# A tile-pipelined attention and expert-lookup layer on 8 cores: a new order of the first three tiles, of the weight loads and of the first selection, and a rewritten second norm

**Trace summary.** How to read it: one execution, slowest core, us unless ns; L and a number is a source line. 1 busy time by engine, 2 the same in 40 slices (tenths; PEclk the granted TensorE clock), 3 DMA queues, 4 the chain that set the end, 5 groups by cost and what they waited for, 6 DMA issues and landing times.

```text
span 3495.9 us, 30943 instructions; the slowest of 8 cores (3481.1 to 3495.9 us)
## 1 busy us (share of the span) xinstructions
PE 1648.8 (47%) x7920; PEld 715.4 (20%) x7920; DVE 2101.4 (60%) x5165; ACT 801.4 (23%) x1266; POOL 1166.3 (33%) x1034
## 2 busy tenths in 40 slices
PE   4454454445545454454535545344554445445323
PEld 1222121212212122121212212121221212212100
DVE  1457567574666757567575656757566675756644
ACT  2232131312213131231313214131231313223000
POOL 0123333333333333333333333333333333334332
PEclk8666676666666676676666666666666666667555
DMA  9399999999999999999999999999999999999999
GB/s 174 52 178 170 181 171 170 180 168 179 169 177 174 170 179 169 182 169 167 181 169 182 169 182 170 167 183 168 182 170 179 175 170 178 168 180 171 172 169 158
DMA packets 165115, 596.29 MB, mean 171 GB/s; under 512 B 18000, under 2 KB 20176, under 8 KB 164944
## 3 DMA queue, kind: packets, MB, share of 16 engines
q0 software_dynamic: 154720, 550.57, 96.9%
q1 hardware_dynamic: 10224, 43.75, 3.6%
HBM read 1123.78 MB, written 20.97 MB: 327 GB/s over the span
## 4 chain that ended last, share of the span: by engine, by line
DMA 54%; PE 17%; issue 13%; DVE 12%; ACT 3%; POOL 2%; DVEq 0%; POOLq 0%; ACTq 0%; SPq 0%
DMA ring<-expt,fi 52%; PE psA L328 7%; PE psU L474 6%; DVE diagb L719 2%; DVE ring L709 2%; POOL ring L302 2%; PE psT L321 1%; ACT tb L502 1%; DMA wqkv<-wqkvT 1%; PE psT L409 1%; PE psA L399 1%; DVE ti L656 1%; PE psA L386 1%; DVE pk L675 1%; DVE xnb L624 1%
## 5 line engine op out<-in xcount | busy, mean ns | idle before, releaser
L709 DVE SCALAR_TENSOR_TENSOR ring<-ring,xnb 128x1024 bf16<-128x1024 bf16 x1024 | 1247.4, 1223 | 1151.0 <-DMA ring<-expt,fi 1149.3
L302 POOL DMA_INDIRECT ring<-expt,fi x1024 | 1160.4, 1133 | 2307.7 <-PE psU L474 1975.8
L474 PE MATMUL psU<-ring,diagb 128*128 128x512 bf16 x2048 | 840.3, 533 | 974.8 <-DVE diagb L719 918.2
L474 PEld LDWEIGHTS psU<-ring,diagb 128*128 128x128 bf16 x2048 | 219.2, 122 | 1253.5 <-issue 1198.2
L565 ACT ACTIVATE hg<-hd 128x4 f32<-128x4 f32 x256 | 52.6, 205 | 1438.4 <-DVE ring L709 1434.1
L719 DVE TENSOR_SCALAR diagb<-identb,hg,wall 128x128 bf16<-128x128 bf16 x1024 | 252.3, 319 | 0.5 <-ACT hg L565 0.5
L328 PE MATMUL psA<-wqkv,tb 128*128 128x512 bf16 x832 | 239.0, 441 | 14.6 <-DMA wqkv<-wqkvT 9.8
L386 PE MATMUL psA<-kring,r 64*128 64x384 bf16 x256 | 113.8, 444 | 270.3 <-DMA skr<-skd 195.8
L541 ACT ACTIVATE expb<-psA,nmax 128x384 bf16<-128x384 f32 x256 | 142.0, 579 | 238.3 <-DVE nmax L628 209.9
L565 ACT ACT_TABLE_LOAD x105 | 134.7, 1283 | 170.1 <-DVE ring L709 167.9
L321 PE MATMUL psT<-identb,nat 128*128 128x128 bf16 x800 | 70.8, 240 | 197.2 <-DVE nat L617 121.3
(11 more groups left out here) (68 smaller groups left out, 1498.7 us busy)
## 6 DMA issues: line engine op xcount, KB each, us to landing
ring<-expt,fi POOLq DMA_INDIRECT x1024
skd<-stg SPq DMA_DIRECT2D x16, 768.0 KB
skr<-skd SPq DMA_DIRECT2D x16, 768.0 KB, 11.4
xb<-xh SPq DMA_DIRECT2D x18, 512.0 KB, 15.8
out<-xb SPq DMA_DIRECT2D x16, 512.0 KB, 10.5
wqkv<-wqkvT POOLq DMA_DIRECT2D x3, 2048.0 KB, 35.6
wq<-wqT POOLq DMA_DIRECT2D x1, 4096.0 KB, 88.0
wout<-woutT POOLq DMA_DIRECT2D x1, 2048.0 KB, 59.6
```

Source lines behind the costliest of these rows:

```text
L302: e.indirect_dma_start(out=slot(u), out_offset=None, in_=expt[:, :], in_offset=IndirectOffsetOnAxis(ap=fi32[:, c:c + 1], axis=0),).then_in ...
L474: m = e.matmul(psU[:, 512 * half:512 * (half + 1)], diagb[:, d:d + 128], slot(i)[:, 1024 + 512 * half:1024 + 512 * (half + 1)], start=(s = ...
L709: e.scalar_tensor_tensor(out=dn, in0=dn, scalar=1.0, in1=xnb[:, D * (k % 2):D * (k % 2 + 1)], op0=AO.mult, op1=AO.mult, accum_out=hd[:, c: ...
```

**Timings so far.**

| what | before |
| --- | --- |
| time, median of 3 runs | 3498.15 us |
| the profiled execution: its time | 3497.66 us |
| the profiled execution: span of the slowest core (core 1) | 3495.9 us |
| span of the other cores | 3481.1 to 3493.8 us |
| busy, TensorE matmul / VectorE / ScalarE / GpSimd | 1648.8 / 2101.4 / 801.4 / 1166.3 us |
| chain that ended last: share of DMA | 54% |
| gather queue (software_dynamic): share of 16 DMA engines | 96.9% |

**Task.**

```python
x = L0_attn_x                                   # (4, 4096, 1024) f32
x = x + attn(layernorm(x), w_qkv, w_out, rel_emb)
xn = rmsnorm(layernorm(x), norm_w)
q = (xn @ w_q.T).reshape(b, t, 8, 2, 128)
s1, i1 = top_k(q[..., 0, :] . keys[:, :, 0, :], 8)     # 256 keys per side and head
s2, i2 = top_k(q[..., 1, :] . keys[:, :, 1, :], 8)
fs, pk = top_k(s1[..., :, None] + s2[..., None, :], 8) # 8 of the 64 sums
fi = take_along_axis(i1[..., :, None] * 256 + i2[..., None, :], pk)
hidden = gelu(einsum(xn, expert_down[fi])) * relu(fs)
out = x + einsum(hidden, expert_up[fi])
```

**Change tried.** The plan gets a first part of its own: tile 2 is loaded, normed and projected to queries first and its skew started, and the keys and values of tiles 2, 0 and 1 follow. The intermediate tiles of tiles 0 and 1 lie in the ring's slots. Of the weights the query part is loaded first, and the expert query weights come in two halves with the keys between them. The first query tile's selection comes in parts of 1, 3 and 4 heads. In the second norm the statistics of each half stand right behind that half's residual addition, and the subtraction and the product with the weight come ahead of the scaling. The rest of the diff (semaphore counts, operand shapes) follows from that.

```diff
+def sel_parts(n):
+
+    return [(0, 1), (1, 3), (4, 4)] if n == 0 else [(0, 4), (4, 4)]
+
+
+def parts_before(n):
+    return sum(len(sel_parts(m)) for m in range(n))
...
+    def first_steps():
+
+
+        a = [("st", 2, 1, None), ("ln1", 2, 0, None), ("tx", 2, 0, "T0"), ("st", 0, 1, None),
+             ("ln1", 0, 0, None), ("q", 2, 0, "A0"), ("q", 2, 1, "A1"), ("tx", 0, 0, "T1"),
+             ("st", 1, 1, None), ("ln1", 1, 0, None), ("qt", 2, 0, "T0"), ("tx", 1, 0, "T1"),
+             ("qe", 2, 0, "A2"), ("qe", 2, 1, "A3"), ("qe", 2, 2, "A0"), ("qe", 2, 3, "A1"),
+             ("skew", 2, 0, None)]
+        for j, t in enumerate((2, 0, 1)):
+            a += [("k", t, 0, f"A{(2 * j + 2) % 4}"), ("k", t, 1, f"A{(2 * j + 3) % 4}")]
+        a += [("kt", 2, 0, "T0"), ("kt", 0, 0, "T1"), ("kt", 1, 0, "T0")]
+        for j, t in enumerate((2, 0, 1)):
+            a += [("v", t, 0, f"A{2 * j % 4}"), ("v", t, 1, f"A{(2 * j + 1) % 4}")]
+        for kind, t, i, bank in a:
+            put(kind, t, i, bank)
...
-            a += [(4, "k", 0, "A0"), (4, "k", 1, "A1"), (4, "v", 0, "A2"), (4, "v", 1, "A0"),
-                  (3, "kt", 0, "T1"), (0, "x", 0, None)]
-            return a
-        a += [(4, "q", 0, "A0"), (4, "q", 1, "A1"), (4, "k", 0, "A2"), (3, "qt", 0, "T1"),
-              (1.5, "qe", 0, "A0"), (1.5, "qe", 1, "A1"), (4, "k", 1, "A2"),
-              (1.5, "qe", 2, "A0"), (1.5, "qe", 3, "A1"), (0, "skew", 0, None),
-              (4, "v", 0, "A2"), (3, "kt", 0, "T0"), (4, "v", 1, "A0"), (10, "gap", 0, None)]
+        a = []
+        if t > 2:
+            a += [(3, "st", 1, None), (2, "ln1", 0, None), (2, "tx", 0, "T0"),
...
-              (4, "ln2", 0, None),
+              (3, "ln2", 0, None),
               (3, "tn", 0, "T0"), (4, "fq", 0, "A2"), (4, "fq", 1, "A3"), (4, "fq", 2, "A0"),
-              (3, "ft", 0, "T1"), (4, "fq", 3, "A1"), (2.5, "sim", 0, "A2"), (2.5, "sim", 1, "A3"),
-              (3, "ft", 1, "T0"), (2.5, "sim", 2, "A0"), (2.5, "sim", 3, "A1"), (5, "sel", 0, None),
-              (2.5, "sim", 4, "A2"), (2.5, "sim", 5, "A3"), (2.5, "sim", 6, "A0"),
-              (2.5, "sim", 7, "A1"), (5, "sel", 1, None)]
+              (3, "ft", 0, "T1"), (4, "fq", 3, "A1")]
+        for h in range(8):
+            if h == 2:
+                a.append((3, "ft", 1, "T0"))
+            a.append((2.5, "sim", h, f"A{(h + 2) % 4}"))
+            for i, (h0, nh) in enumerate(sel_parts(t - 2)):
+                if h == h0 + nh - 1:
+                    a.append((3 + nh / 2, "sel", i, None))
...
-    for t in range(NQT + 2):
+    first_steps()
+    for t in range(2, NQT + 2):
...
+    def nat_x(t):
+        return ring[:, 3072 * t:3072 * t + 1024] if t < 2 else nat[:, 0:1024]
+
+    def nat_k(t):
+        return ring[:, 3072 * t + 2048:3072 * t + 3072] if t < 2 else nat[:, 1024:2048]
+
+    def tb_x(t):
+        return ring[:, 3072 * t + 1024:3072 * t + 2048] if t < 2 else tb[:, :]
...
-        e.dma_start(out=xtile(0), in_=xh[0:128, :]).then_inc(s_x[0], 16)
+        e.dma_start(out=xtile(2), in_=xh[256:384, :]).then_inc(s_x[2], 16)
         e.dma_start(out=identb[:, :], in_=identd).then_inc(s_const, 16)
         e.dma_start(out=relf[:, :], in_=relTd).then_inc(s_relf, 16)
-        e.dma_start(out=xtile(1), in_=xh[128:256, :]).then_inc(s_x[1], 16)
+        for t in range(2):
+            e.dma_start(out=xtile(t), in_=xh[128 * t:128 * (t + 1), :]).then_inc(s_x[t], 16)
...
-        for part, s in ((1, s_wk), (2, s_wv), (0, s_wqq)):
+        for part, s in ((0, s_wqq), (1, s_wk), (2, s_wv)):
...
-        e.dma_start(out=wq.rearrange("p (c o) -> p c o", o=2048),
-                    in_=wqT.rearrange("(c p) o -> p c o", p=128)).then_inc(s_wq, 16)
-        e.dma_start(out=keys.rearrange("p (c o) -> p c o", o=256),
-                    in_=keysTd.rearrange("(c p) o -> p c o", p=128)).then_inc(s_keys, 16)
+        for half in range(2):
+            e.dma_start(out=wq.rearrange("p (c o) -> p c o", o=2048)[:, :, 1024 * half:1024 * (half + 1)],
+                        in_=wqT.rearrange("(c p) o -> p c o", p=128)[:, :, 1024 * half:1024 * (half + 1)]
+                        ).then_inc(s_wq[half], 16)
+            if half == 0:
+                e.dma_start(out=keys.rearrange("p (c o) -> p c o", o=256),
+                            in_=keysTd.rearrange("(c p) o -> p c o", p=128)).then_inc(s_keys, 16)
...
-            if s % 32 == 0:
-                e.wait_ge(s_fi, 2 * k + s // 32 + 1)
+            for i, (h0, _) in enumerate(sel_parts(k)):
+                if s == 8 * h0:
+                    e.wait_ge(s_fi, parts_before(k) + i + 1)
...
-                    free_after("kt", t, 0)
-                    free_after("v", t, 0)
-                    free_after("v", t, 1)
+                    for tt in ((0, 1, 2) if t == 2 else (t,)):
+                        free_after("kt", tt, 0)
+                        free_after("v", tt, 0)
+                        free_after("v", tt, 1)
...
-                else:
-                    for half in range(2):
-                        b, v = filled["o", t, half]
-                        e.wait_ge(s_free[b], v)
-                chain(e.bn_stats(out=bns[:, 0:6], in_=xtile(t)[:, 0:512]))
-                chain(e.bn_stats(out=bns[:, 6:12], in_=xtile(t)[:, 512:1024]))
+                    chain(e.bn_stats(out=bns[:, 0:6], in_=xtile(t)[:, 0:512]))
+                    chain(e.bn_stats(out=bns[:, 6:12], in_=xtile(t)[:, 512:1024]))
...
+                    chain(e.scalar_tensor_tensor(out=xsc, in0=xtile(t), scalar=bna[:, 0:1],
+                                                 in1=normw[:, :], op0=AO.subtract, op1=AO.mult))
...
-                chain(e.tensor_scalar(out=xsc, in0=xtile(t), scalar1=bna[:, 0:1], scalar2=lnsm[:, 2:3],
-                                      op0=AO.subtract, op1=AO.mult))
-                settle()
-                e.tensor_tensor(out=xnb[:, D * (n % 2):D * (n % 2 + 1)], in0=xsc, in1=normw[:, :],
-                                op=AO.mult).then_inc(s_xn, 1)
+                settle()
+                e.tensor_scalar(out=xnb[:, D * (n % 2):D * (n % 2 + 1)], in0=xsc, scalar1=lnsm[:, 2:3],
+                                scalar2=None, op0=AO.mult).then_inc(s_xn, 1)
...
+                e.wait_ge(s_free[st.bank], st.u + 1)
+                chain(e.bn_stats(out=bns[:, 6 * i:6 * (i + 1)], in_=h1))
...
+                h0, nh = sel_parts(n)[i]
                 par = 64 * (n % 2)
-                hs = 32 * i
-                b, vv = filled["sim", t, 4 * i + 3]
+                hs, m = 8 * h0, 8 * nh
+                b, vv = filled["sim", t, h0 + nh - 1]
```

More of the change, by code:

```diff
@@ L48, in put @@
         steps.append(Step(kind, t, i, bank, u))
-    def tile_steps(t):
-        a = [(3, "st", 1, None), (2, "ln1", 0, None), (2, "tx", 0, "T0")]
-        if t < 2:
-            a += [(4, "k", 0, "A0"), (4, "k", 1, "A1"), (4, "v", 0, "A2"), (4, "v", 1, "A0"),
-                  (3, "kt", 0, "T1"), (0, "x", 0, None)]
-            return a
-        a += [(4, "q", 0, "A0"), (4, "q", 1, "A1"), (4, "k", 0, "A2"), (3, "qt", 0, "T1"),
[3 rows of a table removed]
+    def first_steps():
+        a = [("st", 2, 1, None), ("ln1", 2, 0, None), ("tx", 2, 0, "T0"), ("st", 0, 1, None),
[3 rows of a table added]
+             ("skew", 2, 0, None)]
[6 more added lines that the diff above has]
+            put(kind, t, i, bank)
+    def tile_steps(t):
+        a = []
+        if t > 2:
+            a += [(3, "st", 1, None), (2, "ln1", 0, None), (2, "tx", 0, "T0"),
[4 rows of a table added]
         for h in range(16):
@@ L209, in build_core_program @@
     s_wk, s_wv, s_wqq = sem("s_wk"), sem("s_wv"), sem("s_wqq")
-    s_wout, s_wq, s_keys = sem("s_wout"), sem("s_wq"), sem("s_keys")
+    s_wout, s_keys = sem("s_wout"), sem("s_keys")
+    s_wq = [sem("s_wq0"), sem("s_wq1")]
     s_x = [sem(f"s_x{i}") for i in range(3)]
@@ L230, in build_core_program @@
     filled = {(s.kind, s.t, s.i): (s.bank, s.u + 1) for s in plan if s.bank}
+    xln_count = {s.t: 1 + n for n, s in enumerate(s for s in plan if s.kind == "ln1")}
     rstd_count = {(s.i, s.t): 1 + n for n, s in enumerate(s for s in plan if s.kind == "st")}
+    def nat_x(t):
[4 more added lines that the diff above has]
+        return ring[:, 3072 * t + 1024:3072 * t + 2048] if t < 2 else tb[:, :]
     def slot(u):
@@ L250, in sp @@
             t = st.t
-            if st.kind == "x" and t >= 1 and t + 1 < NT:
+            if st.kind == "x" and t + 1 < NT:
                 if t + 1 >= 5:
                     e.wait_ge(s_ost[(t + 1) % 3], 16 * ((t + 1 - 2) // 3))
-                elif t + 1 >= 3:
-                    e.wait_ge(s_xln, t - 1)
+                else:
+                    e.wait_ge(s_xln, 3)
                 e.dma_start(out=xtile(t + 1), in_=xh[128 * (t + 1):128 * (t + 2), :]
@@ L270, in sp @@
                 if n:
-                    e.wait_ge(s_fi, 2 * n)
+                    e.wait_ge(s_fi, parts_before(n))
                 e.dma_start(out=skr[:, :],
```

(88 more changed lines are left out.)

**After the run.** Faster: a run takes 1.0% less time than it did.

The changed kernel took 3461.56 us (median of 5 runs, 3460.91 to 3462.43) beside 3497.61 us for the kernel before (3496.94 to 3501.35): 36.0 us less, a ratio of 0.9895 with a 95% interval of 0.9882 to 0.9909.

The account below looks back on a forecast made before the run. It took the DMA engines to bound the kernel once gathers run, so the first gather's start sets the end. Gains of 26 us (scores), selection at 6 instead of 12.2 us, and 1 or 2 us (norm) summed to 34: 3464 us, range 3450 to 3478.

Parts of the forecast that it names:

- main step: Gather phase: the DMA engines bound the kernel once gathers run, so whatever the first gather gains, the end gains.
- The prediction of 34 us: Whole kernel: the summed gain from an earlier first gather is 34 us, ending at 3464 us.
- the new order 26 us: Before the scores: with query weights first, scores start at 74 us instead of 99.91 us, a gain of 26 us.
- the twelve half projections of keys and values: Ahead of the scores: twelve halves at 2.8 to 3.3 us each take 34 to 39 us from about 40 us.
- the gathers should not run dry: Behind the first gather: the next part's 24 units come while the first eight are still being transferred.
- the smaller first part: First selection with its similarities: one head estimated at 6 us, against 12.2 us for four heads.
- The second norm: Ahead of the first gather: the shorter second norm gives 1 or 2 us.
- strongest way to the other side: All 16 tiles: reordered norm and finer plan delay units some 2.5 us each, ending at 3506 us; slower at 0.03.

**Why the prediction was right, and where two of its terms were off.**

The main cause of the 36.0 us: the kernel's end is tied to the first gather of expert rows, since behind it the DMA engines are nearly always full (the packets of the gather queue take 98.0% of the span of the 16 engines), and the change brought the first gather forward by 39.1 us (mean over the cores, 159.7 to 120.5 us). Of this the new order of tiles and weights alone is worth 33.6 us in time, measured with the first selection and the second norm put back. The loading order of the weights is needed for it: with key and value weights loaded ahead of the query weights again, but all else changed, the gain was only 18.5 us.

The prediction's main step was right: once the gathers run, the DMA engines bound the kernel, so whatever the first gather gains, the end gains. It holds where the ring of 11 slots does not run empty. On one chip the kernel with the first selection in two parts of four heads, the one that has the old norm as well, and the one with three parts and the first four units moved ahead had their first gathers at 128.0, 129.7 and 123.7 us (means over the cores), and all needed between 3334.4 and 3335.4 us from there to the end. A saving spread over the 16 tiles, by the rewritten norm, can't be the cause: without that norm, and with the first selection in two parts, 33.6 us remain.

The prediction of 34 us was close to the 36.0 us measured, but that closeness is partly luck: two of its terms were wrong and made up for each other.

The first: it gave the new order 26 us, and the first row maxima of the scores came 30.7 us earlier. It put the twelve half projections of keys and values at 2.8 to 3.3 us each. They took 2.0 us (13.3 and 10.5 us for six each, on the slowest core). The prediction had priced them from the two slowest stretches of the kernel before, of two halves each; in its windows, the matmuls of both came 0.43 us apart for most of their length:

```profile
26.50:32.20 5.70, 5.62 (x16) 2.00 (x16) 0.00 (x0) 0.58 (x1) 0.00 (x0) 1.00 1.08 173
38.30:44.90 6.60, 6.55 (x20) 2.44 (x21) 0.00 (x0) 0.59 (x1) 0.00 (x0) 0.54 1.07 174
```

The same kernel ran the next four halves in 9.06 us, and all twelve in about 29 us (an estimate from its rows: 5.62, 6.54 and 9.06 us for the eight of the first two tiles, and some 8 us for the third). So the 34 to 39 us of the prediction were too much even for the old order, and the new order took 23.9 us. The windows of the changed kernel on core 5:

```profile
38.00:45.00 7.00, 6.98 (x20) 2.59 (x21) 0.00 (x0) 1.30 (x3) 0.00 (x0) 0.59 1.05 210
45.00:51.20 6.20, 6.20 (x31) 2.78 (x30) 0.00 (x0) 1.88 (x4) 0.00 (x0) 1.00 1.07 175
53.50:64.20 10.70, 10.56 (x52) 4.64 (x49) 0.00 (x0) 4.29 (x8) 0.00 (x0) 1.00 1.04 207
```

The third column from the right is the granted clock. It is 0.59 in the first 7 us, which came after some 6 us of transposes and waits (from the end of the query projection at 32.3 us to 38.0 us), and then 1.00, which is 2.4 GHz, while projections followed each other with 2.3 us of transposes between keys and values. In the kernel before, the first value projections had a clock of 0.54, after a wait of 6 us for weights. At the full clock 32 matmuls took 7.07 us, 0.22 us each, against 0.43 us at the lower one. The Trainium skill, TensorE: Matmul & The Clock Gate, section "Wait — 56ns, not 53.3ns?", gives 426.7 and 215.7 ns for a matmul of 512 columns at the two clocks; the trace agrees. One row does not fit: the first projections of the kernel before began at 0.43 us per matmul although the granted clock reads 1.00 there, and no run shows why.

The second: it held that "the gathers should not run dry", and gave the smaller first part, one head instead of four, its 6 us in full. The start did come 6.6 us earlier by it, but the ring did run dry. Eleven slots carry the DMA engines for some 36 us (gathers issued from 119.2 us on, share full until 155 us). The first slot comes free only after the last part of the selection, the next tile's norm and its projections. The chain of waits of the changed kernel shows this way, on which no step is a DMA:

```profile
137.80 0.70 DVE sel L748
138.70 0.69 DVE bns L645
139.39 0.60 DVE bns L646
141.32 0.82 DVE nat L664
142.39 1.02 PE psT L366 x8
143.49 1.02 ACT tb L550
144.75 5.99 PE psA L373 x16
...
151.44 1.07 ACT L614
...
155.23 2.36 PE psA L373 x8
157.59 0.85 PE psU L522 x2
```

From the last selection (sel, L748) it goes through the statistics and the norm of the next tile (L645, L646, L664), its transposes and query projections (L366, L373), the table load for the gelu (L614) behind ScalarE's copies of those projections, and half a key projection, to the first matmul that frees a slot (psU, L522), 19.0 us after the last indices are started (138.59 us). The kernel before needed nearly the same, 18.8 us:

```profile
171.94 0.19 DVE L700 SCALAR_TENSOR_TENSOR fi<-sel 128x32 int32<-128x32 f32 x1
...
190.73 0.77 PE L474 MATMUL psU<-ring,diagb 128*128 128x512 bf16 x2
```

But its first gather led its last indices by 10 us, and now it leads them by 19 us: the part of one head starts 6.6 us earlier, and three parts instead of two end 2.5 us later on VectorE (24.9 against 22.4 us on the slowest cores). The ring of the kernel before had some 5 us of slack (161.7 us and 36 us are 197.7, and the twelfth gather was issued at 192.3 us); 9 us more were taken, and about 4 us are missing.

That the gap is what gives the time back was tested from both sides. With two parts of four heads the first gather comes 7.4 us later, the gap is gone (a DMA share of 1.02 instead of 0.94 in the 60 us behind the first gather), and the gain is 37.2 us, no smaller than the 36.0 and 34.3 us of the full change. With the three parts kept and the first four units (the work that frees a ring slot each) put ahead of the next tile's work, the gap shrinks (share 0.99) and the gain is 40.5 us. With both edits there is no gap to close, and the gain is 37.8 us. These differences are no larger than the spread between single runs, but the mean span of the eight cores, over all executions, shows the same more steadily: 35.2 us less than before with two parts, 34.9 us with the full change, 39.6 us with the early units, 35.7 us with both edits. And from the first gather to the end, on the chips of these runs and in one profiled execution each, the kernels with the gap needed 3341.9 and 3343.3 us and the others 3333.4 to 3335.4 us; on the chip of the first measurement it was 3333.5 us with the gap and 3329.4 us before. So the early first part is worth nothing by itself, and some 3 to 4 us once a slot is freed in time (40.5 against 37.8 us, and 39.6 against 35.7 us by the mean span).

The second norm was predicted at 1 or 2 us, and that held: the first query tile's norm became 1.4 us shorter (5.5 to 4.1 us), and with the old norm put back beside two parts of four heads the mean span was 1.7 us longer. The prediction's strongest way to the other side, that the reordered norm and the finer plan delay the units by 2.5 us in each of 16 tiles (by its own figures some 3504 us, not quite the 3506 us it names), did not occur: beyond the gap the gather phase is as full as before, with a DMA share of 1.03 from 200 to 385 us on the slowest core of each.

**What to carry to other kernels.**

When a saturated transfer phase follows a serial start, everything that brings its first transfer forward counts, up to the point where the buffers run empty: work out how long the buffers carry the transfers, and when the first one is given back, and compare the two. An earlier first request that makes the later ones later, and leaves the release of the buffers where it was, only moves the wait. Cost work from rows at the clock that it will run at, and not from the slowest rows alone: the same twelve half projections took about 29 us in pieces and 23.9 us put together, and a single matmul 0.43 or 0.22 us.

**What was not expected of the hardware.**

The same kernel before took 3497.6 us on one chip and 3508.3 us on two others, with the same work (whether the chip or the occasion makes the difference was not tested), so that differences of 4 us between kernels are safe only beside each other on one chip. The mean span of the eight cores spread less than the slowest core: 0.7 us over the five executions of the changed kernel on the first chip, against 1.5 us. In one execution the spans of the eight cores differ by 12.6 us (after, 3446.8 to 3459.4 us) to 20.3 us (first selection in two parts, 3453.0 to 3473.3 us), and the first gathers of the changed kernel by 5.1 us on one chip and 12.9 us on the other.
